# Graph convolution with a residual layer norm: fewer blocks held in SBUF, splits chosen by estimated clocks, and another start of the last step

### What is the reference?

```python
def _layernorm(x, axis=-1, eps=1e-05):
    m = jnp.mean(x, axis=axis, keepdims=True)
    v = jnp.var(x, axis=axis, keepdims=True)
    return (x - m) / jnp.sqrt(v + eps)

def _L0_gnn_ref(h, adj, I, lambda_):
    lambda_max = 1.0 + jax.nn.relu(lambda_)
    alpha = (2.0 * lambda_max - 2.0) / lambda_max
    beta = 2.0 / lambda_max
    Ak = alpha * I + beta * adj
    row_sum = Ak.sum(axis=1)
    d_inv_sqrt = jnp.power(row_sum, -0.5)
    d_inv_sqrt = jnp.where(jnp.isinf(d_inv_sqrt), 0.0, d_inv_sqrt)
    A = d_inv_sqrt[:, None] * Ak * d_inv_sqrt[None, :]
    return A @ h

# x: 8192 x 128, adj: 8192 x 8192, float32
x = _layernorm(x + _L0_gnn_ref(x, adj, eye, lambda_), axis=-1)
```

### Which lines change?

Three things change together. The number of held blocks that may cover a step falls from 14 to 12 up to step 6 and from 11 to 10 behind it, with 19 slots as before. The quota of split halves is replaced by a walk through the program with estimated clocks of DMA, ACT, DVE and PE, which gives each block 0, 1 or 2 split halves, whichever lets its product end first (ties go to fewer). The last step begins with rows 5 and 6, takes its rotating banks in another order, and VectorE prepares the first block of that step ahead of row 15's scale, the second ahead of the scaling of y, the third ahead of y's two parts, and puts the scales of all rows behind the fifth.

```diff
-HELD_MAX = 11
-HELD_EARLY = 14
+HELD_MAX = 10
+HELD_EARLY = 12
 EARLY_TO = 6
...
+PLAIN_US = 1.73
+SPLIT_US = 1.41
+HI_US = 1.06
+LO_US = 1.2
...
+FIRST_FINAL = (5, 6)
+DEFERRED = ("scale", "ready", "parts")
+FINAL_CHAIN = {0: "scale", 1: "ready", 2: "parts"}
+SCALES_AT = 4
...
-            again.sort(key=lambda x: (x.r < np_ - RESIDENT - 2, x.r))
+            again.sort(key=lambda x: (x.r not in FIRST_FINAL, x.r < np_ - RESIDENT, x.r))
...
-        vector = 0.6 * gathers + 2.6 * len(st.sums) + (4.0 if st.ups else 2.25 * self.np_)
-        tensor = 3.41 * products + (1 if st.ups else 0.45 * self.np_)
-        even = int((0.97 * tensor - vector) / 1.45)
-        if st.t < self.np_ // 2:
-            even = min(even, int((tensor - LOAD_US * loads + 4) / 0.31))
-        return max(0, min(2 * products, even))
...
+        def choose(b, st, first):
+            nonlocal act, dve, pe
+            oldest = st.t if st.ups else st.t - 1
+            begin = max(pe, landed[b])
+            if first and first.g is not None and self.bank_free(first) > 0:
+                begin = max(begin, taken[self.bank_free(first) - 1])
+            best = None
+            for n in ((2,) if b.c < oldest else (0, 1, 2) if b.c >= SPLIT_FROM else (0,)):
+                a, v, p = act, dve, begin if n == 2 else max(begin, y_at[b.c])
+                p += PLAIN_US * (2 - n)
+                ends = []
+                for i in range(n):
+                    m = len(half_end) + i
+                    bufs = HI_BUFS + (2 * WIDE_SLOTS if st.t >= WIDE_FROM else 0)
+                    old = (half_end + ends)[m - bufs] if m >= bufs else 0.0
+                    a = max(a, landed[b], old) + HI_US
+                    v = max(v, a + 0.1) + LO_US
+                    p = max(p, v + MARGIN_US, parts_at[b.c]) + SPLIT_US
+                    ends.append(p)
+                if best is None or p < best[0]:
+                    best = p, a, v, n, ends
...
-            dve.wait_ge(y_ready, NP)
-            link(nc.vector.tensor_tensor(eps[:, :], d_all[:, :], d_all[:, :], ALU.mult))
...
-            gather_to(plan.first_final)
+            def row_scales():
+                dve.wait_ge(y_ready, NP)
+                link(nc.vector.tensor_tensor(eps[:, :], d_all[:, :], d_all[:, :], ALU.mult))
...
             for q, (e, b) in enumerate(final_blocks):
                 split_lo(b)
+                if FINAL_CHAIN.get(q) == "scale":
+                    scale(LAST)
+                elif FINAL_CHAIN.get(q) == "ready":
+                    ready(LAST)
+                elif FINAL_CHAIN.get(q) == "parts":
+                    parts(LAST)
+                if q == SCALES_AT:
+                    gather_to(plan.first_final)
+                    row_scales()
```

More of the change, by code:

```diff
@@ L34 @@
 LOAD_US = 2.49
+PLAIN_US = 1.73
+SPLIT_US = 1.41
+HI_US = 1.06
+LO_US = 1.2
+GATHER_US = 0.65
+FLAT_US = 2.1
+SUM_US = 2.75
+MARGIN_US = 0.3
+FIRST_FINAL = (5, 6)
+DEFERRED = ("scale", "ready", "parts")
+FINAL_CHAIN = {0: "scale", 1: "ready", 2: "parts"}
+SCALES_AT = 4
 FLAT_FROM = 11
@@ L139, in arrange @@
             at = max(at, 4)
-        out, todo = order[:at] + [("fold", row)], ["rows", "scale", "ready"]
+        out, todo = order[:at] + [("fold", row)], ["rows", "scale", "ready", "parts"]
         for e in order[at:]:
@@ L160, in __init__ @@
         self.place()
+        self.split()
     def choose(self, np_):
@@ L173, in choose @@
         return held
[L175 to L181, removed]
-        vector = 0.6 * gathers + 2.6 * len(st.sums) + (4.0 if st.ups else 2.25 * self.np_)
-        tensor = 3.41 * products + (1 if st.ups else 0.45 * self.np_)
-        even = int((0.97 * tensor - vector) / 1.45)
-        if st.t < self.np_ // 2:
-            even = min(even, int((tensor - LOAD_US * loads + 4) / 0.31))
-        return max(0, min(2 * products, even))
     def number(self):
-        self.products, self.sums, self.flats, self.halves, self.loads = [], [], [], [], []
-        self.split_end, self.plain_end = {}, {}
+        self.products, self.sums, self.flats, self.loads = [], [], [], []
         self.at, self.release = {}, {}
         self.last_lower, self.row_user = {}, {}
-        self.gathers, self.half_step = [], []
+        self.gathers = []
         pos = 0
         for st in self.steps:
[L197 to L201, removed]
             for kind, e in st.order:
@@ L229, in number @@
                         self.products.append(b)
[L230 to L242, removed]
                         if b not in self.at:
@@ L248, in number, with split, land, gather_to @@
                             self.last_lower[b.r] = e
-        self.wide_half = next(n for n, v in enumerate(self.half_step) if v >= WIDE_FROM)
+        final = self.steps[-1]
+        rotating = [x for x in final.items if x.g is not None]
+        self.first_final = rotating[0].g
+        self.turn_bank = (self.first_final + 2) % BANKS
+        for i, x in enumerate(rotating):
+            x.bank = (self.first_final + i % 2) % BANKS
+    def split(self):
+        self.halves, self.split_end, self.plain_end = [], {}, {}
+        self.wide_half = None
+        last_t = self.steps[-1].t
+        dma, act, dve, pe = 5.0, 0.0, 0.0, 0.0
+        ended, finished, landed, y_at, parts_at, scaled_at = {}, {}, {}, {}, {}, {}
+        half_end, taken = [], [0.0] * len(self.gathers)
+        seen = [0]
+        self.estimate = {}
+        def land(b):
+            nonlocal dma
+            dma = max(dma, ended.get(b.prev, 0.0) + 0.3) + LOAD_US
+            landed[b] = dma + 1.0
+        def gather_to(count):
+            nonlocal dve
+            while seen[0] < count:
+                x = self.gathers[seen[0]]
+                dve = max(dve, finished[x]) + GATHER_US
+                taken[seen[0]] = dve
+                seen[0] += 1
+        def chain(kind, r):
+            nonlocal dve, pe
+            if kind == "fold":
+                dve = max(dve, flat_end) + 0.5
+                if r >= 1:
+                    x = self.last_lower[r]
+                    if x.g is not None:
+                        gather_to(x.g + 1)
+                    dve = max(dve, finished[x]) + 0.65
+                scaled_at[r] = dve
+            elif kind == "rows":
+                pe = max(pe, scaled_at[r] + 0.1) + 0.5
+                finished[self.row_user[r]] = pe + 0.2
+            elif kind == "scale":
+                gather_to(self.row_user[r].g + 1)
+                dve += 0.7
+                self.estimate[r] = dve
+                scaled_at[r] = dve + 1.3
+            elif kind == "ready":
+                dve = max(dve, scaled_at[r]) + 0.8
+                y_at[r] = dve
+            elif kind == "parts":
+                dve += 1.0
+                parts_at[r] = dve
+        def choose(b, st, first):
[19 more added lines that the diff above has]
+                    best = p, a, v, n, ends
+            pe, act, dve, n, ends = best
+            half_end.extend(ends)
+            ended[b] = pe
+            if n and self.wide_half is None and st.t >= WIDE_FROM:
+                self.wide_half = len(self.halves)
+            for h in range(2 - n, 2):
+                b.halves.append((h, len(self.halves)))
+                self.halves.append(2 * b.m + h + 1)
+            if n:
+                self.split_end[b.c] = 2 * b.m + 2
+            if n < 2:
+                self.plain_end[b.c] = 2 * b.m + 2
+        flat_end = 0.0
+        for st in self.steps[:-1]:
+            for kind, e in st.order:
+                if kind == "sum":
+                    land(e)
+                    if e.flat:
+                        act = flat_end = max(act, landed[e]) + FLAT_US
+                        ended[e] = act
+                    else:
+                        dve = max(dve, landed[e]) + SUM_US
+                        ended[e] = dve
+                elif kind == "mul":
+                    for b in e.blocks:
+                        if b not in landed:
+                            land(b)
+                        choose(b, st, e if b is e.blocks[0] else None)
+                    finished[e] = pe + 0.2
+                    if e.g is not None:
+                        gather_to(e.g - LAG + 1)
+                elif st.t < last_t - 1 or kind not in DEFERRED:
+                    chain(kind, e)
+        final = self.steps[-1]
+        items = [e for _, e in final.order]
+        blocks = [(e, b) for e, x in enumerate(items) for b in x.blocks]
+        ends = {e: q for q, (e, _) in enumerate(blocks)}
+        for q, (e, b) in enumerate(blocks):
+            if b not in landed:
+                land(b)
+            choose(b, final, items[e] if b is items[e].blocks[0] else None)
+            if q in FINAL_CHAIN:
+                chain(FINAL_CHAIN[q], last_t)
+            if q == SCALES_AT:
+                gather_to(self.first_final)
+                dve += 1.8
+            for f, end in ends.items():
+                if end == q:
```

(40 more changed lines are left out.)

### What does the profiler show before the change?

The page is one execution under the profiler, slowest core; times in us unless marked ns, Lnnn a source line. Parts: engine busy times, 40 slices in busy tenths (PEclk is TensorE's granted clock), DMA queues, the critical chain, the costliest instruction groups (busy, mean ns, idle before and its releaser), DMA issues.

```text
span 962.0 us, 8786 instructions
## 1 busy us (share of the span) xinstructions
PE 827.1 (86%) x2760; PEld 512.7 (53%) x2760; DVE 662.8 (69%) x1021; ACT 499.7 (52%) x602; POOL 101.4 (11%) x119
## 2 busy tenths in 40 slices
PE   0087797798898998899899999899989998999996
PEld 0032342343343464556565666567767766777774
DVE  0521521613514477798989898978898988889996
ACT  6343043042040553848373636368796754679782
POOL 2000000000000000000000100000011100424532
PEclk9999999999999999999999999999999999999999
DMA  8999999999999999999999999899999999798790
GB/s 361 420 420 420 420 419 420 421 419 420 418 417 421 418 419 417 421 419 418 420 384 409 371 401 369 348 344 422 419 417 405 399 410 387 284 399 344 283 346 33
DMA packets 56492, 372.82 MB, mean 388 GB/s; under 512 B 6400, under 2 KB 6400, under 8 KB 12544
## 3 DMA queue, kind: packets, MB, share of 16 engines
q1 hardware_dynamic: 56448, 372.27, 95.1%
HBM read 368.05 MB, written 4.19 MB: 387 GB/s over the span
## 4 chain that ended last, share of the span: by engine, by line
PE 45%; DMA 27%; DVE 16%; issue 5%; ACT 5%; SPq 1%; POOL 0%; POOLq 0%; DVEq 0%; ACTq 0%
DMA slot<-adj_dram 15%; DMA slot<-flat_dram 12%; PE prod L537 11%; PE prod L550 7%; PE prod L552 6%; PE prod L554 6%; PE resident L537 6%; DVE slot_r L640 6%; PE resident L550 3%; ACT slot L849 2%; PE resident L554 2%; PE resident L552 2%; DVE part L632 2%; ACT hi L842 2%; DVE acc L648 2%
## 5 line engine op out<-in xcount | busy, mean ns | idle before, releaser
L842 ACT ACTIVATE hi<-slot 128x1024 fp32r<-128x1024 f32 x224 | 230.5, 1053 | 164.3 <-PE prod L554 63.1
L640 DVE TENSOR_TENSOR slot_r<-slot,hi 128x1024 fp32r<-128x1024 f32 x224 | 270.6, 1238 | 48.9 <-ACT hi L842 48.5
L537 PE MATMUL prod<-slot,y 128*128 128x512 f32 x592 | 271.6, 600 | 26.0 <-DMA slot<-adj_dram 22.5
L849 ACT ACTIVATE slot<-slot 128x2048 f32<-128x2048 f32 (+3 forms) x122 | 172.3, 1413 | 231.0 <-DMA slot<-flat_dram 230.8
L537 PEld LDWEIGHTS prod<-slot,y 128*128 128x128 f32 x592 | 111.5, 192 | 152.5 <-issue 144.2
L648 DVE TENSOR_TENSOR acc<-acc,prod 128x512 f32<-128x512 f32 x151 | 101.7, 680 | 115.3 <-PE prod L537 103.2
L537 PE MATMUL resident<-slot,y 128*128 128x512 f32 x288 | 132.6, 597 | 18.3 <-DMA slot<-adj_dram 18.3
L550 PE MATMUL prod<-hi,y_hi 128*128 128x512 f32 x274 | 127.9, 467 | 8.7 <-DVE slot_r L640 8.6
L552 PE MATMUL prod<-slot_r,y_hi 128*128 128x512 f32 x330 | 130.4, 395 | 0.0
L554 PE MATMUL prod<-hi,y_lo 128*128 128x512 f32 x274 | 107.6, 393 | 0.0
L537 PEld LDWEIGHTS resident<-slot,y 128*128 128x128 f32 x288 | 53.2, 191 | 77.5 <-issue 75.3
(11 more groups left out here) (93 smaller groups left out, 713.2 us busy)
## 6 DMA issues: line engine op xcount, KB each, us to landing
slot<-adj_dram SPq DMA_DIRECT2D x256, 1024.0 KB, 12.3
slot<-flat_dram SPq DMA_DIRECT2D x87, 1024.0 KB, 13.4
y<-x_dram SPq DMA_DIRECT2D x16, 256.0 KB, 6.6
slot<-x_dram SPq DMA_DIRECT2D x16, 256.0 KB, 9.8
out_dram<-slot SPq DMA_DIRECT2D x16, 256.0 KB, 9.0
lam_sb<-lam_dram SPq DMA_DIRECT2D x1, 0.5 KB, 2.9
```

Of the source, the lines that this page charges most:

```text
L537: mm = pe.matmul(bank(x), y[:, p, k * D:(k + 1) * D], slots[b.slot][:, k * W:(k + 1) * W], start=(begins and done == 1), stop=(last and do ...
L640: nc.vector.tensor_tensor(slots_r[b.slot][:, cols], slots[b.slot][:, cols], hi_part(n, F32), ALU.subtract).then_inc(lo_ready, 1)
L842: nc.scalar.activation(hi_part(n), slots[b.slot][:, h * HALF:(h + 1) * HALF], ACT.Copy).then_inc(hi_ready, 1)
L849: ins = nc.scalar.activation(part_of, part_of, ACT.Copy, accum_out=flat_sum[:, b.r, k, j:j + 1])
```

### How long did it take before?

| what | before |
|---|---|
| median of three, us | 962.88 (962.45 to 964.46) |
| profiled execution, its own time, us | 963.83 |
| its span, us | 962.0 |
| PE busy, us (share) | 827.1 (86%) |
| DVE busy, us (share) | 662.8 (69%) |
| ACT busy, us (share) | 499.7 (52%) |
| DMA, MB and mean GB/s | 372.82 MB, 388 |
| loads for a flat sum / all other block loads | 87 / 256 |

### What was predicted before the run?

It took DMA as the bound up to about 480 us, then PE with VectorE close behind; 963 + 5 (loads) - 6 (last step's start) - 7 (middle) = 955 us, 943 to 967 in 8 of 10 cases.

### Did it help?

Change in run time: -1.1%.

The kernel after takes 953.31 us (median of 4, 953.08 to 953.5) against 963.67 us (962.45 to 964.52) for the kernel before on the same chip: a ratio of 0.9893, 95% interval 0.9876 to 0.991. The prediction was 955 us, 943 to 967. The profiled execution took 953.13 us; its span is 951.3 us against 962.0.

What follows compares the result with a forecast made beforehand.

Steps and rivals of the forecast that it cites:

- the right bound: Whole kernel: DMA bounds up to about 480 us, then PE with VectorE close behind; the end is PE's work plus idle time.
- the right way: Whole kernel: faster by over 0.2% with chance 0.70, within 0.2% with 0.08, slower by over 0.2% with 0.22.
- Fewer held blocks: Lower limits turn three held blocks flat, adding three 1 MB loads of 2.5 us each; about 5 us lost.
- two repeat loads: In or near the DMA-bound front: two of the three added loads, costing about 5 us together.
- the third, in the last step: Third added load, in the last step, where the DMA moves only 293 GB/s; costs nothing.
- The middle: 480 to 790 us: PE idles 14 us; free slots and better placed splits give back half, 7 us.
- free slots: 480 to 790 us: one or two more, together with splits placed by VectorE's time, give back 7 us.
- The rival that the forecast named: Middle: greedy walk loads VectorE, delaying row sums; loses some 5 us, time about 967 us; slower by over 0.2%: 0.22.
- The start of the last step: Last step's start: blocks prepared ahead remove most of PE's 5.08 us hole and the slow matmuls behind it, about 6 us.
- the hole of 5.08 us as VectorE's alone: Last step's start: PE idles until VectorE, first running row 15's scale and all rows' scales, has split the first block.

### Why was the prediction right, and which of its terms were not?

The kernel went from 963.67 to 953.31 us (ratio 0.9893, interval 0.9876 to 0.991); the forecast was 955 us, from 5 us lost to more loads, 6 us won at the start of the last step and 7 us won in the middle. The main cause of the gain is that TensorE waits less for VectorE's splits: its idle time between 480 and 935 us fell from 22.1 to 12.0 us, and its waits that ended with a split by VectorE fell there from 22.0 to 10.6 us. Over the whole span TensorE idles 8.2 us less (134.9 to 126.7) and is busy 2.5 us less (827.1 to 824.6); together that is the change of the span, 962.0 to 951.3. The forecast named the right bound, TensorE's work plus its idle time behind the front that the DMA bounds, and the right way. That it came within 2 us is partly luck: each of its three terms was off, and their errors cancelled in part.

**Fewer held blocks: forecast a loss of 5 us, measured 1.7 to 1.8.** Setting the limits alone made the kernel slower, 965.66 against 963.86 us (ratio 1.0018, interval 1.0008 to 1.0027); putting the old limits back into the new kernel gave 951.58 us, 1.7 us less than with the new ones (there the intervals of the two ratios overlap). The forecast charged 5 us for two repeat loads in or near the stretch in which the DMA is full, and nothing for the third, in the last step. The runs show the reverse. With the limits alone the scale of row 7 still came at 479.4 us (479.5 before), row 11's 1.1 us later, and the last step began 0.5 us sooner (796.78 against 797.28 us); the DMA moved 392 GB/s between 480 and 660 us instead of 379, which is 13 x 180 us or 2.3 MB of the 3 MB added, so most of the added bytes went where it had room. But the span ended 3.1 us later in these two profiles, and with the old limits in the new kernel the last step began 0.7 us later and the span ended 1.9 us sooner. The loss lies in the last step. By the kernel's plan the third block is multiplied there now instead of in step 12: twelve matmuls of 0.23 us, 2.8 us by this estimate. Whether it is this product or its load that costs the time no run separates.

**The middle: forecast 7 us between 480 and 790 us from free slots and splits together, measured 8.4 us of idle time up to 660 us, all of it from the splits.** Up to 790 us the fall is 5.8 us (13.8 to 8.0), because the hole at the start of the last step, 4.35 us, now lies in that stretch. With the lower limits alone TensorE still idled 9.0 us between 480 and 660 us; with the old limits in the new kernel it idled 0.2. So the free slots did nothing there. The choice of splits by estimated clocks mostly gives products beside VectorE's row sums no split halves, and products behind them two. With the old quota back in the new kernel TensorE idled 8.1 us in that stretch, waiting for VectorE's splits, and the time was 956.14 us, 2.8 us more than the new kernel's; it is less than the idle time because the start of the last step gives part of it back. With as many split halves per step as the new kernel but spread evenly it idled 5.3 us. So of the 7.7 us between the old quota and the new kernel, one trace of each, fewer splits in those steps bring 2.9 (8.13 to 5.28) and their places 4.8. The rival that the forecast named, a greedy choice that loads VectorE and delays the row sums, did not come: VectorE's busy time between 480 and 660 us fell from 160.2 to 155.0 us, and row 11's scale came at 662.0 us instead of 670.3.

**The start of the last step: forecast 6 us, measured 1.1 us with the new splits, more without them.** Adding the new start to a kernel with new limits and new splits changed 954.39 to 953.31 us, with intervals that overlap. Adding it to a kernel with new limits and the old quota changed 965.66 to 956.14 us, and the hole was gone. The forecast took the hole of 5.08 us as VectorE's alone, and for the kernel before that was right: ScalarE had the first half ready 13 us before VectorE took it up. The step that failed is that the forecast priced the start by itself, as if the middle's gain left it as it was. TensorE comes to the last step 15.3 us sooner in the new kernel (776.93 against 792.20 us), and the load of its first block is issued only 2.3 us sooner (766.91 against 769.25). So TensorE still waits 4.35 us there: 16 loads of the rows' own x, 4 MB, stand in the DMA's queue ahead of the last step's first block, ScalarE waits 11.94 us for that block, VectorE for ScalarE, TensorE for VectorE. With the new splits and the old start that block was ready only 1.3 us before VectorE was, so the new start had little to win. With those 16 loads issued behind the last step's first eight blocks instead, the hole went and the kernel took 948.0 us (ratio 0.9836, interval 0.9819 to 0.9854, against 0.9893 for the new kernel), 5.3 us less.

**Why the parts do not add up.** On top of the lower limits the new splits alone bring 11.3 us (965.66 to 954.39) and the new start alone 9.5 us (965.66 to 956.14), but both together 12.4 (to 953.31), 8.4 us less than the sum. With the new splits TensorE comes to the last step so early that it meets the late block, whatever VectorE does; with the 16 loads out of the way 5.3 of the 8.4 us come back. This is also why an even spread of the splits, which idles 4.8 us more in the middle, took 953.97 us, the same time as the new kernel within the intervals: TensorE came 3.7 us later, its hole at the last step was 1.34 us instead of 4.35, and the slow matmuls behind the hole, 1.6 us, were gone. The last step itself gives some back too: its first matmul starts 16.0 us sooner than before (781.28 against 797.28 us), the span ends 10.7 us sooner. The product more that it holds is 2.8 us of the difference by the estimate above, and ahead of its last matmuls TensorE waits 3.10 us instead of 0.85; why it does was not tried.

**What stays open.** The new start's 9.5 us without the new splits is more than the hole and its slow matmuls. In that pair of profiles row 14's scale already came at 756.3 instead of 761.1 us, 4.8 us sooner, so only the other half lies behind it. The only edit that acts ahead of row 15's scale is that y's two parts are made one product later than y's scaling; no run took that edit alone, and the two profiles differ also in stretches of lower clock (0.96 and 0.98 between 400 and 480 us).

There is a second loss to the DMA in the new kernel: between 700 and 710 us it moves 93 GB/s. The stretch (length, PE, PEld, DVE, ACT, POOL busy, PE's granted clock, DMA share, GB/s), the waits of SyncE's queue between 480 and 790 us (us in total, times, longest) and its timeline, all in the new kernel:

```profile
700.00:710.00 10.00, 10.00 (x39) 6.95 (x39) 9.79 (x17) 10.00 (x18) 1.01 (x1) 1.00 0.23 93
```

```profile
SPq L592 <- PE resident L664: 30.8, 3, 18.3
```

```profile
691.16 0.43 SPq L602 DMA_DIRECT2D slot<-adj_dram  x1
709.91 0.33 SPq L593 DMA_DIRECT2D y<-x_dram  x1
710.28 2.40 SPq L602 DMA_DIRECT2D slot<-adj_dram  x5
```

A 256 KB load of x waits 18.3 us for a product that still reads its buffer, and from 691.16 us on no block load is issued until 710.28. The Trainium skill says, in "DMA: Bandwidth & Descriptors", section "Anatomy of one DMA — SWDGE (gpsimd) path", that a semaphore wait happens on the issuing sequencer before dispatch and not in the DMA engines. The rows agree for SyncE's queue, which is not the path of that section's title: it issues nothing for 18.3 us, and the DMA's share falls to 0.23. TensorE is busy all through these 10 us; what the loss is worth was not tried.

### What carries over to other kernels?

Two changes on one path should not be priced each by itself from the trace before. What makes an engine arrive sooner uses up the lead that its data had: ask when the data itself arrives, and move its loads forward too. Here a lead of 23 us from the load's issue to TensorE's arrival became 10, a hole of 5.1 us shrank by 0.7 us only, and moving 4 MB of loads that were not urgent behind eight blocks that were gave 5.3 us. Work that an engine can take or leave, like the split halves, is best put where that engine has no chain of its own to run; here that took 4.8 us of idle time out of the middle, though the kernel's time did not show it while the next step's first block was late. When gains on one path are tested alone and together, a sum larger than what both bring shows that another limit lies close behind, and the trace shows which.

### What did the runs show of the hardware?

A hole of TensorE can cost more than its length. In the new kernel the granted clock was 0.57 in the stretch behind the hole of 4.35 us, and in the kernel before 0.53 in the 3.62 us behind the hole of 5.08 us (first row: new kernel, second: before; columns as above):

```profile
781.00:785.00 4.00, 3.72 (x10) 2.95 (x11) 3.86 (x9) 3.06 (x3) 1.01 (x1) 0.57 1.03 426
...
797.28:800.90 3.62, 3.62 (x9) 2.84 (x10) 3.62 (x4) 0.71 (x1) 0.00 (x0) 0.53 1.02 425
```

In the new kernel nine matmuls of 512 columns started there 0.33 to 0.43 us apart, most of them 0.43, instead of 0.23; a granted clock near one half is the lower of the two levels, 1.2 instead of 2.4 GHz. From 781.28 to 785.00 us is 3.72 us against 9 x 0.23 = 2.1, so 1.6 us more. After the hole of 1.34 us, in the kernel with the splits spread evenly, the granted clock stayed at 1.00. The Trainium skill gives in "TensorE: Matmul & The Clock Gate", section "Wait — 56ns, not 53.3ns?", 426.7 ns from start to start for 512 columns at the lower clock and 215.7 ns at the higher. The traces agree on the first with 0.43 us; for the second they show 0.23 us for these matmuls, each with a weight load of its own, and 0.23 is what counts here.
